# Shared weight loads in the value products, fp32 x on GpSimd, and a reordered group 1 in an attention and scan kernel

## The diff under test

It has three parts. In `products`, matmuls that share a stationary operand now run behind one weight load: in `conv_v` the x window serves `wh` and `wlo` (6 loads for 9 matmuls), in `values` the exponentials serve `vh` and `vl` (2 loads for 3). For groups 4 to 7 the fp32 `xn` is made by GpSimd (`full_x`), and ScalarE makes `xh` from the raw x and no longer from `xn`; the split of the scan's weights on GpSimd moves from step 1 to step 3. In TensorE's program, `conv_v(1)` stands ahead of the shifted scores of group 0, and the scores of group 1 stand inside them, behind the low parts.

```diff
--- before.py
+++ after.py
@@ -239,7 +239,7 @@
 
         gn_in = sem("gn_in"); gn_rows = sem("gn_rows"); std_ok = sem("std_ok"); agg_ok = sem("agg_ok"); own_ok = sem("own_ok"); base_ok = sem("base_ok"); eps_added = sem("eps_added"); inverse_ok = sem("inverse_ok"); over_ok = sem("over_ok"); inner_ok = sem("inner_ok"); gn1_ok = sem("gn1_ok"); gn2_ok = sem("gn2_ok")
 
-        xn_done = sem("xn_done"); xn1_ok = sem("xn1_ok"); hi0_rest = sem("hi0_rest"); hi_done = sem("hi_done"); lo_done = sem("lo_done")
+        xn_done = sem("xn_done"); xn1_ok = sem("xn1_ok"); xn_pool = sem("xn_pool"); hi0_rest = sem("hi0_rest"); hi_done = sem("hi_done"); lo_done = sem("lo_done")
         qk_mm = sem("qk_mm"); v_mm = sem("v_mm"); kk_done = sem("kk_done"); qk_done = sem("qk_done"); factors = sem("factors"); qk_factors = sem("qk_factors"); qkl_done = sem("qkl_done"); qk_scales = sem("qk_scales")
         qq_done = sem("qq_done"); k_moved = [sem(f"k_moved{s}") for s in range(4)]; ql_moved = [sem(f"ql_moved{s}") for s in range(4)]; kl_moved = [sem(f"kl_moved{s}") for s in range(4)]; kl_by_pool = [sem(f"kl_by_pool{i}") for i in range(len(BY_POOL))]
         v_done = sem("v_done"); s_mm = sem("s_mm"); max_done = sem("max_done"); shifted = sem("shifted"); shifted_half = sem("shifted_half")
@@ -394,6 +394,16 @@
             for g in range(2):
                 lo_qk(g, g)
 
+
+            def full_x(g):
+                pool.wait_ge(raw_in[g], 16)
+                pool.wait_ge(lo_done, g - 1)
+                half = TP // 2
+                pieces_of = ((slice(0, half), bi1), (slice(half, TP), bi1l)) if g == NG - 1 else ((slice(0, TP), bi1),)
+                for rows, offset in pieces_of:
+                    last = nc.gpsimd.tensor_scalar(xn[:, g % 2, rows], raw[:, g, rows], sc1[:], offset[:], ALU.mult, ALU.add)
+                last.then_inc(xn_pool, 1)
+
             def split_scan_weights():
                 n = [0]
 
@@ -404,7 +414,7 @@
 
                 pool.wait_ge(wl_in, 16 * 3)
                 pool.wait_ge(gn1_ok, 1)
-                pool.wait_ge(qkl_done, 4)
+                pool.wait_ge(qkl_done, 6)
                 link(nc.gpsimd.tensor_scalar(cst_w[64:65, :], b_row[64:65, :], G_TOP, -G_TOP, ALU.min, ALU.max))
                 link(nc.gpsimd.tensor_scalar(cst_w[96:97, :], b_row[96:97, :], G_TOP, -G_TOP, ALU.min, ALU.max))
                 link(nc.gpsimd.tensor_scalar(wsh[:], wb[:], G_TOP, -G_TOP, ALU.min, ALU.max))
@@ -426,7 +436,11 @@
             def step(g, s, quarter):
                 if exists(g + 2):
                     lo_qk(g + 2, (s + 2) % 4)
-                if g == 1:
+                if g == 0:
+                    full_x(4)
+                if exists(g + 5):
+                    full_x(g + 5)
+                if g == 3:
                     split_scan_weights()
 
             over_groups(pool, step)
@@ -486,19 +500,17 @@
             def normalise(g, s, quarter):
 
                 act.wait_ge(raw_in[g], 16)
-                if not isinstance(g, int) or g >= 2:
+                if g >= 2:
                     act.wait_ge(lo_done, g - 1)
-                first, last = (bi1f if g == 0 else bi1), (bi1l if g == NG - 1 else bi1)
-                if first is last:
-                    nc.scalar.activation(xn[:, s % 2], raw[:, g], ACT.Identity, bias=first[:], scale=sc1[:]).then_inc(xn_done, 1)
+                if g:
+                    nc.scalar.activation(xn[:, s % 2], raw[:, g], ACT.Identity, bias=bi1[:], scale=sc1[:]).then_inc(xn_done, 1)
                 else:
                     half = TP // 2
-                    if g == 0:
-                        inner_cols = slice(DIL, DIL + W)
-                        nc.scalar.activation(xh[0][:, 0:half, inner_cols], raw[:, 0, 0:half], ACT.Identity, bias=first[:],
-                                             scale=sc1[:]).then_inc(hi_done, 1)
-                    nc.scalar.activation(xn[:, s % 2, 0:half], raw[:, g, 0:half], ACT.Identity, bias=first[:], scale=sc1[:])
-                    nc.scalar.activation(xn[:, s % 2, half:TP], raw[:, g, half:TP], ACT.Identity, bias=last[:],
+                    inner_cols = slice(DIL, DIL + W)
+                    nc.scalar.activation(xh[0][:, 0:half, inner_cols], raw[:, 0, 0:half], ACT.Identity, bias=bi1f[:],
+                                         scale=sc1[:]).then_inc(hi_done, 1)
+                    nc.scalar.activation(xn[:, s % 2, 0:half], raw[:, g, 0:half], ACT.Identity, bias=bi1f[:], scale=sc1[:])
+                    nc.scalar.activation(xn[:, s % 2, half:TP], raw[:, g, half:TP], ACT.Identity, bias=bi1[:],
                                          scale=sc1[:]).then_inc(xn_done, 1)
 
 
@@ -508,11 +520,19 @@
                     nc.scalar.activation(xh[1][:, :, DIL:DIL + W], raw[:, 1], ACT.Identity, bias=bi1[:],
                                          scale=sc1[:]).then_inc(hi_done, 1)
                     return
-                act.wait_ge(xn_done, g)
-
-                if not isinstance(g, int) or g >= 4:
-                    act.wait_ge(v_mm, g - 3)
-                nc.scalar.activation(xh[s][:, :, DIL:DIL + W], xn[:, s % 2], ACT.Copy).then_inc(hi_done, 1)
+                inner = xh[s][:, :, DIL:DIL + W]
+                if g < 4:
+                    act.wait_ge(xn_done, g)
+                    nc.scalar.activation(inner, xn[:, s % 2], ACT.Copy).then_inc(hi_done, 1)
+                    return
+
+                act.wait_ge(raw_in[g], 16)
+                act.wait_ge(v_mm, g - 3)
+                half = TP // 2
+                pieces_of = ((slice(0, half), bi1), (slice(half, TP), bi1l)) if g == NG - 1 else ((slice(0, TP), bi1),)
+                for rows, offset in pieces_of:
+                    last = nc.scalar.activation(inner[:, rows], raw[:, g, rows], ACT.Identity, bias=offset[:], scale=sc1[:])
+                last.then_inc(hi_done, 1)
 
 
             def evac_qk(g, s):
@@ -578,11 +598,8 @@
                         nc.scalar.activation(ph[e][:, j], shifted_bank(g, j), ACT.Exp, scale=s_scale[:]).then_inc(done, 1)
                 if g == 0:
                     evac_v(1, 1)
-                    normalise(4, 0, 1)
                 if exists(g + 4):
                     hi(g + 4, s)
-                if exists(g + 5):
-                    normalise(g + 5, (s + 5) % 4, quarter + (s + 5) // 4)
                 if g and g < NG - 3:
                     evac_v(g + 1, 1 - s2)
                 if g >= NG - 2:
@@ -808,6 +825,8 @@
                     dve.wait_ge(xn_done, 1)
                 if g == 1:
                     dve.wait_ge(xn1_ok, 1)
+                if g >= 4:
+                    dve.wait_ge(xn_pool, g - 3)
                 nc.vector.tensor_tensor(xl[s][:, :, DIL:DIL + W], xn[:, s % 2], xh[s][:, :, DIL:DIL + W],
                                         ALU.subtract).then_inc(lo_done, 1)
 
@@ -981,9 +1000,22 @@
 
         @block.tensor
         def _(pe):
-            def products(out_ap, pairs):
-                for n, (lhsT, rhs) in enumerate(pairs):
-                    last = nc.tensor.matmul(out_ap, lhsT, rhs, start=(n == 0), stop=(n == len(pairs) - 1))
+            def with_loaded(to, lhsT, rhs, first=False):
+                return pe.add_instruction(mybir.InstMatmult(
+                    start_tensor_calc=first, stop_tensor_calc=False, ldweights=False, tile_size=(P, P), tile_position=(0, 0),
+                    bass_skip_group_check=True, name=nc.get_next_instruction_name(), engine=pe.engine,
+                    ins=[pe.lower_ap(rhs), pe.lower_ap(lhsT)], outs=[pe.lower_ap(to)]))
+
+
+            def products(out_ap, runs):
+                for n, (lhsT, moving) in enumerate(runs):
+                    if len(moving) == 1:
+                        last = nc.tensor.matmul(out_ap, lhsT, moving[0], start=(n == 0), stop=(n == len(runs) - 1),
+                                                skip_group_check=True)
+                        continue
+                    nc.tensor.ldweights(lhsT)
+                    for m, rhs in enumerate(moving):
+                        last = with_loaded(out_ap, lhsT, rhs, n == 0 and m == 0)
                 return last
 
 
@@ -1040,9 +1072,9 @@
                 elif not isinstance(g, int) or g >= 1:
                     pe.wait_ge(v_done, g)
                 for tp in range(TP):
-                    pairs = [(x_[s][:, tp, DIL * d:DIL * d + W], w_[:, d, for_v])
-                             for w_, x_ in ((wh, xh), (wlo, xh), (wh, xl)) for d in range(KW)]
-                    last = products(value_bank(g)[:, 64 * tp:64 * tp + 64], pairs)
+                    runs = [(x_[s][:, tp, DIL * d:DIL * d + W], [w_[:, d, for_v] for w_ in ws])
+                            for x_, ws in ((xh, (wh, wlo)), (xl, (wh,))) for d in range(KW)]
+                    last = products(value_bank(g)[:, 64 * tp:64 * tp + 64], runs)
                 last.then_inc(v_mm, 1)
 
 
@@ -1119,8 +1151,7 @@
                         t, p = tp // 2, tp % 2
                         r = 2 * tp + 1 - j
```

(14 more changed lines are left out.)

## The program it belongs to

```python
def attention(X):                        # X: (8, 64, 128, 32)
    q, k, v = (conv_3x3_dilation_2(X, W_, b_) for W_, b_ in ((Wq, bq), (Wk, bk), (Wv, bv)))
    attn = softmax(einsum('bhqf,bhkf->bhqk', q, k))      # over each row of 128 positions
    return einsum('bhqk,bhkf->bhqf', attn, v)

def scan(inputs):                        # along the width, from the last column back
    def step(h, xcol):
        g = relu(conv_5_taps_along_height(xcol + h) + b)
        return g, g
    ...

x = x + attention(group_norm(x))
x = x + scan(group_norm(x))
```

## Baseline

| | before |
|---|---|
| time, median of 2 runs | 130.38 us (130.24 to 130.52) |
| profiled execution, its time | 130.52 us |
| its span | 128.5 us (cores 127.6 to 128.5) |
| granted TensorE clock, by core | 0.987 to 0.997 |
| TensorE busy | 117.9 us (92%) |
| VectorE busy | 95.2 us (74%) |
| ScalarE busy | 90.5 us (70%) |
| GpSimd busy | 44.5 us (35%) |
| TensorE's share of the chain that ended last | 73% |

### Its profile

How to read it: one execution, slowest core, us unless ns; L and a number is a source line. 1 busy time by engine, 2 the same in 40 slices (tenths; PEclk the granted TensorE clock), 3 DMA queues, 4 the chain that set the end, 5 groups by cost and what they waited for, 6 DMA issues and landing times.

```text
span 128.5 us, 4788 instructions; the slowest of 8 cores (127.6 to 128.5 us)
## 1 busy us (share of the span) xinstructions
PE 117.9 (92%) x2039; PEld 80.4 (63%) x1868; DVE 95.2 (74%) x407; ACT 90.5 (70%) x169; POOL 44.5 (35%) x81
## 2 busy tenths in 40 slices
PE   2978896999999997997989999999999999999991
PEld 1323452766858765893457777777777777777760
DVE  5887888286998989878776667766666667776662
ACT  4006897799999768994079697795959779595500
POOL 6921969406823034883051113130221313021200
PEclk9999999999999999999999999999999999999996
DMA  3999501210111111100000001001010100101101
GB/s 116 170 305 335 188 20 50 75 49 26 41 46 45 42 36 45 52 0 5 0 0 8 0 0 45 3 5 42 5 42 8 42 3 5 42 5 42 47 0 42
DMA packets 5545, 6.53 MB, mean 51 GB/s; under 512 B 1138, under 2 KB 3892, under 8 KB 5524
## 3 DMA queue, kind: packets, MB, share of 16 engines
q1 hardware_dynamic: 5332, 6.04, 16.1%
q0 software_dynamic: 192, 0.20, 0.6%
HBM read 3.57 MB, written 1.08 MB: 36 GB/s over the span
## 4 chain that ended last, share of the span: by engine, by line
PE 73%; DVE 9%; DMA 7%; POOL 3%; issue 3%; ACT 2%; SPq 1%; DVEq 0%; POOLq 0%; ACTq 0%
PE ps_qk L1029 9%; PE ps_t L1257 7%; PE ps_s L1257 7%; PE ps_v L986 5%; DMA xo<-x_rows 4%; PE ps_o L1257 4%; PE ps_qk L1257 4%; PE ps_x L1257 4%; PE ps_v L1257 4%; PE ps_t L1098 3%; PE ps_o L986 3%; DMA qq<-qkl 2%; PE ps_t L1085 2%; PE ps_s L1204 2%; POOL pl L424 2%
## 5 line engine op out<-in xcount | busy, mean ns | idle before, releaser
L387 POOL TENSOR_TENSOR qkl<-qk,qq 128x512 f16<-128x512 f32 x8 | 9.4, 1171 | 18.1 <-DVE qq L846 11.5
L1290 PEld LDWEIGHTS <-wsh 128*128 128x128 f16 x127 | 12.2, 96 | 0.0
L1282 PEld LDWEIGHTS <-wsh 128*128 128x128 f16 x127 | 12.1, 96 | 0.0
L863 DVE TENSOR_REDUCE nmax<-ps_s 128x8 bf16<-128x1024 f32 x8 | 9.7, 1217 | 3.2 <-PE ps_s L1057 3.2
L447 POOL TENSOR_TENSOR xrl<-xr,xrh 128x128 f16<-128x128 f32 x7 | 2.9, 419 | 24.1 <-ACT xr L595 24.1
L999 PE MATMUL ps_s<-blank 128*128 128x512 f16 x28 | 8.7, 473 | 2.3 <-DVE blank L716 2.3
L595 ACT ACTIVATE xlh<-xo,affine 64x128 f16<-64x128 f32 x15 | 9.1, 606 | 1.4 <-DVE affine L711 1.1
L540 ACT ACTIVATE gst<-gst,eps 128x1 f32<-128x1 f32 x2 | 0.6, 295 | 12.7 <-DVE gst L687 12.7
L595 ACT ACTIVATE xl<-xo,affine 64x128 f32<-64x128 f32 x14 | 8.4, 602 | 0.2
L625 ACT ACTIVATE res<-xo,wtb 64x128 f32<-64x128 f32 x16 | 8.2, 514 | 0.3
L450 POOL TENSOR_TENSOR xll<-xl,xlh 128x136 f16<-128x136 f32 x7 | 3.1, 442 | 14.4 <-ACT xl L595 14.4
(11 more groups left out here) (339 smaller groups left out, 515.3 us busy)
## 6 DMA issues: line engine op xcount, KB each, us to landing
raw<-x_taps SPq DMA_DIRECT2D x8, 256.0 KB, 8.2
out<-og SPq DMA_DIRECT2D x8, 132.0 KB, 1.8
xo<-x_rows SPq DMA_DIRECT2D x3, 256.0 KB, 3.3
kk<-kk SPq DMA_DIRECT2D x16, 32.0 KB, 1.9
qq<-qkl SPq DMA_DIRECT2D x16, 32.0 KB, 1.9
kl<-qkl SPq DMA_DIRECT2D x10, 32.0 KB, 1.9
wtb<-w_conv SPq DMA_DIRECT2D x1, 289.0 KB, 6.9
xo<-x_rows SPq DMA_DIRECT2D x2, 128.0 KB, 5.7
```

Of the source, the lines that this page charges most:

```text
L387: nc.gpsimd.tensor_tensor(qkl[s][:], qk[s % 2][:], qq[s][:], ALU.subtract).then_inc(qkl_done, 1)
L863: nc.vector.tensor_reduce(nmax[s][:], ps_s[:], AX_X, ALU.max, negate=True).then_inc(max_done, 1)
L1282: nc.tensor.ldweights(wsh[:, 0, :])
L1290: nc.tensor.ldweights(wsh[:, 0, :])
```

## Expected

TensorE was taken to bound the attention stage, with ScalarE and VectorE nearly full. Gains of 0.8 + 0.5 + 0.15 = 1.45 us, less 0.15 us to VectorE, gave 1.3 us: 129.1 us, range 128.3 to 130.2.

## Measured

New time over old: 1.0114, so slower.

| | before | after |
|---|---|---|
| time, median | 130.31 us (129.91 to 131.25, 11 runs) | 131.94 us (131.11 to 132.81, 12 runs) |
| ratio after to before | | 1.0114, 95% interval 1.0082 to 1.0146 |
| profiled execution, its time | 130.52 us | 131.47 us |
| spans of the 8 cores | 127.6 to 128.5 us | 127.7 to 129.5 us |
| weight loads on TensorE | 1868 | 1708 |

The kernel is slower, by about 1.5 us, where 1.3 us of gain were forecast.

What follows compares the result with a forecast made beforehand.

Steps and rivals of the forecast that it cites:

- the reorder: Attention stage: group 1's value convolution fills TensorE's 1.03 us wait for group 0's low q; 0.8 us of gain.
- The shared weight loads: Value convolutions and values stage, fewer loads: 0.5 us through group 5; behind it 0.15 us for one convolution and last values.
- GpSimd was to cost nothing: Groups 4 to 7: fp32 x takes GpSimd 0.76 us, on no path by itself, but VectorE runs slower beside it.
- 0.15 us given back by VectorE: Attention stage: 0.15 us of the summed 1.45 us gain lost to a nearly full VectorE, leaving 1.3 us.
- the relief of ScalarE: fp32 x on GpSimd frees 0.8 us of ScalarE in each of four groups, keeping ScalarE from becoming the limit.
- VectorE at 5.4 us a group: Attention stage: VectorE, slowed by GpSimd, becomes the limit and holds back four groups' rows; gain used up, 130.9 us.

## Review

### Why the prediction was wrong

**The main cause.** The change frees no time on TensorE that the kernel keeps, it adds waits, and more cores run a stretch at the lower clock, where the slowest core sets the time. By estimate from the core spans, two amounts make up the 1.5 us.

The first, 0.4 to 0.6 us, is what every core loses at the full clock (mean span 128.59 us, before 128.0 to 128.2). In the attention stage its largest parts are late DMA moves, 0.22 us ahead of the scores of group 4 and 0.36 us at group 7; waits for VectorE's low half of v are 0.28 us, and the reorder gains some back. With the value products sharing their weight loads, TensorE's program is 160 loads shorter and its packets of instructions (about 16 KB each) arrive at other moments. On six of the eight cores one now lies beside the move of k of group 7, whose issues take up to 2.12 us instead of 1.12 to 1.22 us. On the slowest core it lands after 2.9 instead of 1.8 us, and TensorE waits 0.46 us. With the fetches of the kernel after moved by 57 more and smaller warm-up matmuls and nothing else changed, that wait was gone and cores at the full clock had a mean span of 128.08 us.

The second and larger, the rest of about 1 us, is the clock. On some cores it falls to 1.2 GHz for 3.4 us, on the core shown behind a wait of 0.86 us that was there before and the new one of 0.46 us. With warm-up matmuls in these two waits, cores at the lower clock went from 18 of 104 to 4 of 80, and the time from 131.94 to 131.39 us, the ratio to the kernel before from 1.0114 to 1.0038: 0.55 to 1.0 us given back. That the new wait is needed for the fall is not shown, and much speaks against it. With the GpSimd part alone, two cores fell behind the wait of 0.86 us without the other. With the fetches moved in the kernel after, 8 of 32 cores fell. One of the two slowest cores of the kernel after fell at 12 us, ahead of both waits.

The Trainium skill, in Runtime: NRT & Kernel Launch, section Instruction fetch mechanics, says that each engine's program is refilled in blocks of 16 KiB, 256 instructions, by a DMA queue of its own, and that crossing a block is "mostly hidden". The packets' size agrees. The cost seen here falls on another transfer, since a fetch beside a move adds 1.1 us to the move's landing, and TensorE waits for the move.

**The shared weight loads were to give 0.5 us before group 6 and some of 0.15 us behind.** This is the step that failed most plainly. Its sum was also off: four value convolutions at 0.09 us and four value products at 0.10 to 0.15 us are 0.76 to 0.96 us, not 0.7 at most. The 24 matmuls of the values were said to be paced by their loads, because 25 ns is more than the 13.8 ns of 33 columns. With 16 loads for 24 they still took 0.61 us (0.60 before), and the value convolution with 24 for 36 still took 1.06 us (1.05). A step longer than its columns does not show that the load sets it; what does set the 25 ns no run here shows. The shared loads alone, put into the kernel before, made it 0.8% longer (0.5 to 1.15), with a packet of instructions beside the move of k of group 7 on seven cores.

**The reorder was to give 0.8 us.** The wait of 1.03 us was filled, but it was no fixed hole: it was 0.69 to 1.04 us over the cores, and a fetch lay beside the move that it waited for. The convolution of 1.05 us is longer than that, so the shifted scores of group 0 start 0.13 us later on average. Then the step from group 0 to 1 gains 0.39 us on average, and up to 0.65 us. The next loses 0.18 us, because the value convolution of group 2 waits for VectorE's low half of v. So 0.1 us of 0.8 is left by group 2. Late moves of k of group 1 took part of it: with the fetches moved in the kernel after, the step from group 0 to 1 was 3.81 us on all cores, 0.83 us shorter than before. Moving the fetches alone in the kernel before, by 57 more and smaller warm-up matmuls, closed the same hole: on seven cores the shifted scores of group 0 started 9.38 us after the first group norm's scale and offset were written, where the mean before was 10.30. That did not shorten the kernel either (130.52 beside 130.45 us), since waits for VectorE and for later moves gave the time back.

**GpSimd was to cost nothing, with 0.15 us given back by VectorE.** The direction was right, the size too small. With the GpSimd part alone the kernel took 131.80 us beside 130.95 us, 0.6% longer (0.2 to 1.0), and the step from group 4 to 5 grew by 0.22 us on every core. On the core read for it, the split of the scan's weights, moved two steps later, lies beside VectorE's subtraction of the exponentials (1.51 instead of 1.21 us), and the value convolution waits for the low half of v behind it. The rest of the 0.6% goes with the clock: 13 of 80 cores fell, where 12 of 152 fell before. The prediction had priced the new work on GpSimd and not the moved one. The Trainium skill, in SBUF — State Buffer, section Who interferes with whom, states that a VectorE instruction with two inputs in SBUF contends with a GpSimd instruction that reads SBUF; the trace agrees: this subtraction has two such inputs and took 1.51 us beside GpSimd's, 1.21 us without it. That the relief of ScalarE is needed was right: with the reorder alone, two steps took 5.92 and 5.55 us, and with the whole change 5.43 and 5.25 us.

**VectorE at 5.4 us a group was named as the strongest way to the slower side.** The time it gave, 130.9 us, was below what was measured, and it was not the way that it went. VectorE was busy 4.85 us in a group of 5.25 us. The moves and the clock were missing from the argument: it summed the work of one core and took the moves of k and q as fixed.

**What stays open.** That a late move of k makes TensorE wait, and that moving the fetches alone moves the waits, is shown. An edit that only made the move of k earlier, by putting a copy on VectorE ahead of its low half of v, put a new wait on that half and left the kernel 2.0% slower than before (1.3 to 2.8), so it gives no direct measure of what the late moves cost. Why a core falls to the lower clock in one execution and not in another, behind the same waits, was not found, nor why more cores fell with the change (18 of 104) than without it (23 of 360).

### What to carry to other kernels

Before pricing fewer weight loads, look whether the series is paced by them at all: halve or share the loads of one series and read its step. Where a program is full of short waits on DMA moves, a change in the number of instructions can shift the fetches and with them the waits, here by up to 1 us for a single move; a hole of that size in one trace may be a fetch, and is to be looked up in the DMA view before work is moved into it. On several cores the slowest counts, so idle time of TensorE can cost more than itself where the clock falls behind it on one of them; a few matmuls without use in the wait are a cheap guard, and here gave back 0.55 to 1.0 us.

### What the runs showed of the hardware

- A packet of the instruction queue of about 16 KB beside a pair of 32 KB moves: in the cases shown the pair's issues took 1.9 to 2.35 us instead of 1.14 to 1.16, and the landing 2.8 to 3.1 us instead of 1.8.
- After waits of TensorE of 0.86 and 0.46 us, 1.5 us of work apart, the granted clock was 0.51 for 3.4 us on one core and 1.00 on another with the same waits (0.86 and 0.45 us). With the GpSimd part alone it was 0.50 for 3.3 us behind a wait of 0.86 us by itself.
- A matmul of 33 columns behind its own or a shared weight load took 25 ns either way, one of 64 columns 29 ns.
- Beside GpSimd's two-input fp32 work, VectorE's two-input subtractions took 1.51 instead of 1.21 us and, in one kernel, 1.65 instead of 0.68 us.
